# Writing the mask of each attention unit with eight 32x32 products instead of two of 128x128

### Which function is being tuned?

```python
def look(t):
    p = jnp.pad(t, ((0, 0), (0, 0), (1, 0), (0, 0), (0, 0)))
    return jnp.concatenate([p[:, :, :nw], p[:, :, 1:]], axis=3)
bk2, bv2 = (look(bk), look(bv))
...
mask = (it < jb) | (it > jb + w) | (jb == -1)
sim = jnp.einsum('bhwie,bhwje->bhwij', bq, bk2) * QK_SCALE
sim = jnp.where(mask, -jnp.finfo(sim.dtype).max, sim)
attn = jax.nn.softmax(sim, -1)
out = jnp.einsum('bhwij,bhwje->bhwie', attn, bv2)
```

### Which lines change?

The two products of 128x128 by 256 columns become eight products of 32x32 by 256 columns: for each head four, one for each block of 32 output partitions. For head 0 the block of the identity and of the band lies on the same 32 partitions as the output, for head 1 one block further on, so the eight have eight different places on the array. `band` gets a second copy, turned by 32 partitions, which two DMAs write once, ahead of the first layer; TensorE waits for them once. `alone(pe)` is a semaphore increment that carries the wait by itself.

```diff
-        band = sb(part, "band", [128, 256], BF16)
+        band = sb(part, "band", [128, 2, 256], BF16)
...
                 sp.wait_ge(part_ready, 11)
+                sp.dma_start(band[32:128, 1, :], band[0:96, 0, :]).then_inc(band_in, 16)
+                sp.dma_start(band[0:32, 1, :], band[96:128, 0, :]).then_inc(band_in, 16)
...
-                pool.tensor_copy(band[:, 0:64], mask_bf[:, 128:192]).then_inc(part_ready, 1)
-                pool.tensor_copy(band[:, 64:256], mask_bf[:, 128 + 256 + 64:128 + 512]).then_inc(part_ready, 1)
+                pool.tensor_copy(band[:, 0, 0:64], mask_bf[:, 128:192]).then_inc(part_ready, 1)
+                pool.tensor_copy(band[:, 0, 64:256], mask_bf[:, 128 + 256 + 64:128 + 512]).then_inc(part_ready, 1)
...
                 pe.wait_ge(base_ready, 2)
+                pe.wait_ge(band_in, 2 * 16)
...
                 def scores(l, n):
                     pe.wait_ge(qk_ready, l * U + n + 2)
+                    alone(pe)
                     for par in range(2):
-                        nc.tensor.matmul(s_psum[:, par, 0:256], ident_bf[:, :], band[:, :], start=True, stop=False)
+                        for c in range(4):
+                            to, r = slice(32 * c, 32 * c + 32), slice(32 * ((c + par) % 4), 32 * ((c + par) % 4) + 32)
+                            nc.tensor.matmul(s_psum[to, par, 0:256], ident_bf[r, r], band[r, par, :], start=True, stop=False)
```

More of the change, by code:

```diff
@@ L791, in program @@
         base_ready = sem("base_ready")
+        band_in = sem("band_in")
         w_in = sem("w_in")
```

### Where does the old version spend its time?

How to read it: one execution, slowest core, us unless ns; L and a number is a source line. 1 busy time by engine, 2 the same in 40 slices (tenths; PEclk the granted TensorE clock), 3 DMA queues, 4 the chain that set the end, 5 groups by cost and what they waited for, 6 DMA issues and landing times.

```text
span 4386.9 us, 163251 instructions
## 1 busy us (share of the span) xinstructions
PE 3834.7 (87%) x68384; PEld 2393.1 (55%) x68384; DVE 2898.0 (66%) x4120; ACT 2801.8 (64%) x4567; POOL 2440.9 (56%) x1790
## 2 busy tenths in 40 slices
PE   4888967999889999889999889998899998899997
PEld 1344424666536666446666356665366664466663
DVE  4666534777657767657777657776567776577766
ACT  3566645677656777557776467775567766577764
POOL 2222106777617777437777167775177773477760
PEclk6799957999999999999999989999999999999999
DMA  0000004656505566326666056664155562365651
GB/s 27 2 3 3 3 21 142 173 166 180 157 23 167 171 174 174 92 81 172 174 172 171 28 150 171 174 173 129 47 163 169 171 173 73 107 178 166 174 153 39
DMA packets 310894, 535.57 MB, mean 122 GB/s; under 512 B 46448, under 2 KB 244720, under 8 KB 299760
## 3 DMA queue, kind: packets, MB, share of 16 engines
q1 hardware_dynamic: 310128, 524.76, 41.9%
HBM read 21.50 MB, written 4.19 MB: 6 GB/s over the span
## 4 chain that ended last, share of the span: by engine, by line
PE 47%; issue 13%; DVE 10%; SPq 5%; DMA 4%; POOL 3%; ACT 3%; DVEq 0%; POOLq 0%; ACTq 0%
PE s_psum L1189 6%; PE ov_psum L1219 4%; PE ov_psum L1177 4%; DVE qk_t L1337 4%; PE t_psum L1230 4%; SPq L891 4%; PE ow_psum L1239 4%; DMA stage<-rnx 3%; PE t_psum L1201 3%; PE qk_psum L1284 3%; PE t_psum L1164 2%; PE ow_psum L1289 2%; PE qk_psum L1147 2%; PE qk_psum L1149 2%; PE qk_psum L1148 2%
## 5 line engine op out<-in xcount | busy, mean ns | idle before, releaser
L961 POOL TENSOR_TENSOR swapped<-swapped,rope 128x512 f32<-128x512 f32 x768 | 1164.3, 1537 | 780.6 <-DMA swapped<-xn 779.8
L1344 DVE TENSOR_REDUCE mx<-s_psum 128x8 f32<-128x512 f32 x384 | 265.6, 692 | 676.1 <-PE s_psum L1189 676.1
L1337 DVE SCALAR_TENSOR_TENSOR qk_t<-stage,z 128x1024 f32<-128x1024 f32 x384 | 570.4, 1485 | 77.7 <-DMA stage<-rnx 68.6
L1321 DVE TENSOR_TENSOR z<-qk_psum,rope 128x1024 f32<-128x1024 f32 x384 | 466.4, 1215 | 102.5 <-ACT xn L1021 102.2
L1058 ACT ACTIVATE v_in<-t_psum 128x512 f32<-128x512 f32 x384 | 230.2, 600 | 464.9 <-PE t_psum L1166 463.7
L967 POOL TENSOR_TENSOR z<-z,swapped 128x512 f32<-128x512 f32 x384 | 501.9, 1307 | 0.0
L969 POOL TENSOR_TENSOR z<-z,swapped 128x512 f32<-128x512 f32 x384 | 498.4, 1298 | 0.0
L1021 ACT ACTIVATE xn<-qk_psum 128x1024 f32<-128x1024 f32 x384 | 394.2, 1027 | 127.3 <-PE qk_psum L1149 125.0
L1189 PE MATMUL s_psum<-qk_t 64*32 64x64 f32 x24576 | 399.8, 222 | 63.9 <-issue 63.9
L1219 PEld LDWEIGHTS ov_psum<-v_sh,pT 64*32 64x32 f32 x12288 | 333.1, 107 | 207.2 <-issue 206.7
L1219 PE MATMUL ov_psum<-v_sh,pT 64*32 64x65 f32 x12288 | 389.1, 222 | 52.9 <-DVE rnx L1327 29.2
(11 more groups left out here) (155 smaller groups left out, 7945.0 us busy)
## 6 DMA issues: line engine op xcount, KB each, us to landing
swapped<-xn SPq DMA_DIRECT2D x768, 256.0 KB, 2.8
stage<-rnx SPq DMA_DIRECT2D x1536, 128.0 KB
v_sh<-v_in SPq DMA_DIRECT2D x96, 780.0 KB, 5.7
v_sh<-v_in SPq DMA_DIRECT2D x96, 195.0 KB, 6.2
stage<-in_w_qkv SPq DMA_DIRECT2D x6, 1536.0 KB, 6.6
w_o<-in_w_o SPq DMA_DIRECT2D x6, 512.0 KB, 4.0
x<-in_x_t SPq DMA_DIRECT2D x1, 2048.0 KB, 8.3
x_keep<-x SPq DMA_DIRECT2D x1, 2048.0 KB, 6.3
```

The costliest lines, as they stand in the source:

```text
L961: pool.tensor_tensor(x, x, rope[:, q, 1, :], ALU.mult).then_inc(other_ready, 1)
L1321: dve.tensor_tensor(z[:, n % 2, :, :], qk_psum[:, :, :], rope[:, :, 0, :], ALU.mult).then_inc(own_ready, 1)
L1337: dve.scalar_tensor_tensor(qk_t[:, k, :, WIN:WIN + S], rnb[:, k, :, :], RN_CLAMP, z[:, k, :, :], ALU.max, ALU.mult).then_inc(qk_ready, 1)
```

### How long did it take before?

| | |
|---|---|
| median of 3 runs | 4368.11 us (4367.37 to 4389.46) |
| profiled execution, its own time | 4388.98 us |
| profiled execution, span | 4386.9 us |
| PE busy | 3834.7 us, 87% |
| DVE / ACT / POOL busy | 66% / 64% / 56% |
| granted TensorE clock, mean | 0.933 of full speed |
| instructions of PE and of PEld | 68384 each |

### What did the forecast say?

TensorE was taken to bound the attention part; 0.31 + 0.10 - 0.31 = +0.10 us a unit, 38 us over 384 units, taken as 33 us, gave 4401 us as likeliest, with a range of 4362 to 4436 us.

### Faster or slower?

Slower: a run takes 1.4% more time than it did.

The changed kernel took 4440.7 us (median of 4 runs, 4419.78 to 4457.89), the kernel before 4378.78 us beside it (4 runs, 4367.37 to 4390.59). The ratio is 1.0139, with a 95% interval of 1.0079 to 1.0199: 62 us slower. The range of the prediction ended at 4436 us.

What follows compares the result with a forecast made beforehand.

Steps and rivals of the forecast that it cites:

- TensorE bounds the attention part, and the mask lies on its path.: Attention: mask follows TensorE's one regular wait, so time there is paid in nearly all 384 units; 0.057 us is 0.5%.
- Ahead of the mask a change of tile shape costs another 0.10 us.: Between transposes and mask: the tile shape now changes there too, adding another 0.10 us a unit.
- Mask and gap to the scores stay near 0.31 us even if all eight overlap.: Last of eight pairs starts 0.10 us after the first and streams 0.105 us, so mask to scores stays near 0.31 us.
- 0.105 us of streaming and 0.10 us of gap: After the mask: the last small product streams 0.105 us; 0.10 us is the price of changing tile shape before the scores.
- The sum, +0.10 us a unit or 38 us.: Per unit 0.31 + 0.10 - 0.31 = +0.10 us, 38 us over 384, taken as 33 us for quicker small tiles.
- The copy of the band and the increment cost nothing: The band's copy is paid once and counted as nothing; the increment on TensorE is not mentioned.
- If only four products overlap, 4440 us.: Mask: if only four of the eight small products overlap, another 0.10 us a unit makes 4440 us.
- The rival, that less array work alone lets the clock fall: From the experiments, not the prediction: small products give TensorE less array work per unit, so its clock falls more often.

### Why was the prediction wrong in size?

The main cause of the measured 62 us: TensorE is stopped more often and longer for its next block of instructions while the two DMAs run that shift the values by 32 partitions (975 KB every fourth unit), and its clock falls beside more of these stops. Stops of 1 us or more that no semaphore explains rose from 41 (77 us) to 51 (105 us), and the mean granted clock of the profiled execution went from 0.933 to 0.923, worth about 33 us. The falls of the clock that are not beside such a stop stayed at 30 and 31.

What shows it: with the shifting DMAs left out, the eight small products and the two large ones took the same time, 4230.6 and 4230.0 us, and 6 and 10 stops were left. All 41 stops before and 49 of the 51 after stand at the same place modulo 256 in the order of TensorE's instructions, and each ends 1.2 to 2.3 us behind the landing of a transfer of 16384 bytes on the instruction queue. With 128 increments put in at the top of each layer, and nothing changed in the units, the stops moved by 128 instructions (all 31 that the kernel before then had, and 54 of the changed kernel's 58). What is worked out and not measured by a run of its own is how the 62 us divide into stops, clock and mask.

- **TensorE bounds the attention part, and the mask lies on its path.** In the main it held, though not at full price: with the increment and the copy kept, leaving out two large products for the mask shortened the kernel from 4399.56 to 4341.92 us. That is 58 us of the 84 us by which the distances from transposes to scores shrank (0.219 us in each of 384 units); TensorE waited 17 us longer for VectorE, and the clock fell from 0.937 to 0.931.
- **Ahead of the mask a change of tile shape costs another 0.10 us.** Held: transposes to mask went from 0.49 to 0.58 us. The Trainium skill, TensorEngine Tiling (Array Packing), Key Properties, says that a change of tiling mode drains TensorE; the trace agrees, with 0.09 us and a weight load that no longer runs ahead.
- **Mask and gap to the scores stay near 0.31 us even if all eight overlap.** This step failed. It took 14 ns for each pair of load and product from the scores, where only a stream of 64 pairs had been seen, and so 0.10 us from the first of the eight to the last. That was 0.02 us, about 3 ns from one to the next, and mask and gap became 0.23 us: one product takes 0.28 us and all eight 0.30 us. The other two terms, 0.105 us of streaming and 0.10 us of gap, come out. The Trainium skill, TensorE: Matmul & The Clock Gate, Measured speedup vs the span model, gives about 4 ns for each further tile; the trace agrees.
- **The sum, +0.10 us a unit or 38 us.** Wrong: the median distance from transposes to scores grew by 0.012 us, 5 us in all, and without the shifting DMAs the two forms were 0.6 us apart by medians and 8 us by ratios. That the forecast was slower was right, but not for its reason.
- **The copy of the band and the increment cost nothing** (the copy was counted as nothing, the increment not counted). Wrong for the two together: with them kept and the large products put back, the kernel took 4399.56 us, 0.5% more than before.
- **If only four products overlap, 4440 us.** The median came out at 4440.7 us, which is luck: all eight overlap.
- **What was missing**, and is the failed step that carries most of the 62 us, is any term for what the change does outside its own row. Two large products became eight small ones and an increment, 13 instructions more on TensorE per unit, 2304 more products in the whole program, and the DMA's instruction queue moved 572 transfers where it had moved 554. A longer unit moves the edges between TensorE's blocks of instructions against the shifting DMAs. The trace of the kernel before had shown 41 stops with nothing to wait for, and no term spoke of them:

```profile
PE s_psum L1189 <- issue: 63.9, 35, 2.7
```

The rival, that less array work alone lets the clock fall, is not the main cause: with two extra large products in TensorE's waiting time the kernel stayed at 4449.71 us, and without the shifting DMAs the clock was 0.9455 with either mask. Array work seems to count: with the two extra products ahead of the mask the clock came back to 0.938 with 49 stops, and with no mask at all it was 0.931, with 39 falls away from a stop where the kernel with two large products had 32. But for the change itself these falls hardly moved (30 and 31). That a stop brings the clock down more easily when the unit has less array work isn't borne out: a fall stood beside 22 of 41 stops with the two large products, 37 of 51 with the eight small ones, 30 of 44 with the two large ones and the increment, and 18 of 30 with no mask.

Open is why the block comes too late at one edge and in time at another, and so why the changed program has just 10 stops more. Length alone isn't it: a program with 12 more increments per unit, as long as the changed one, had 28. Moving the program by 128 instructions gave 31 in place of 41 and 58 in place of 51, so the place of its blocks counts. Each of these counts comes from one profiled execution, and how far it varies between executions of one kernel isn't known. The Trainium skill, Runtime: NRT & Kernel Launch, Instruction fetch mechanics, says that the sequencer brings in the program in blocks of 16 KiB (256 instructions) by DMA while it runs and that this is mostly hidden. The trace agrees on the size, 9.08 MB in 554 transfers or 16.4 KB each, and on the 256; beside the shifting DMAs it isn't hidden, with stops of up to 3.2 us.

### What carries over to other kernels?

A stop of TensorE that the profile puts down to "issue" and that comes back in the same unit of every pass is worth reading before an instruction is added: look at what the DMA queues do 5 us earlier and whether a transfer of the instruction queue lands just before the stop ends, count the instructions between such stops (a multiple of 256 here), and expect their number to change with an edit that moves the blocks. A local change should be timed once with the suspected traffic left out; if the two forms then take the same time, the loss is not in the instructions that were changed. Replacing large products by many small ones saves little array time when a change of tile shape comes with it, and it always makes the program longer.

### What was not expected of the hardware?

- TensorE stops for up to 3.2 us at edges between blocks of 256 of its instructions when the next block of 16384 bytes comes late. Of 498 edges in the layers before, 41 had such a stop of 1 us or more, all of them reached 2 to 6 us behind the issue of a DMA that shifts the values (975 KB in two); TensorE went on 1.2 to 1.8 us behind the block's landing.
- Eight products of 32x32 on eight different places start within about 0.02 us of each other (0.30 us for all, 0.28 us for one).
- 128 semaphore increments in a row took TensorE some 23 us, 0.18 us each. Twelve of them per unit, in a stretch where the array waits, still made 224 waits of 0.36 us on average.
- Two DMAs that together move 975 KB every fourth unit, with the waits for them, cost 3% of this kernel: without them 4230.0 us instead of 4369.3 us. Of these 139 us the stops of 1 us or more account for 54 us by themselves (77 us against 24 us).
- The kernel before alone spread from 4352 to 4394 us over 33 runs, with the granted clock from 0.944 to 0.932; 10 us more of clock lost went with about 7 us more of time.
